# Six hot target blocks instead of four in a graph kernel's dense edge matrix

**Profile.** How to read it: one execution, slowest core, us unless ns; L and a number is a source line. 1 busy time by engine, 2 the same in 40 slices (tenths; PEclk the granted TensorE clock), 3 DMA queues, 4 the chain that set the end, 5 groups by cost and what they waited for, 6 DMA issues and landing times. The chain is left out here.

```text
span 2916.3 us, 52084 instructions
## 1 busy us (share of the span) xinstructions
PE 2338.1 (80%) x13974; PEld 2094.8 (72%) x13974; DVE 1261.8 (43%) x3577; ACT 932.4 (32%) x2684; POOL 1412.0 (48%) x1484
## 2 busy tenths in 40 slices
PE   6999689888869667776567775667765899999999
PEld 5899678887768446676366765467664799999988
DVE  6499866664443434343434443434433532111121
ACT  3688678784112240000210000300002423333322
POOL 2777677773024527777247776077773011111041
PEclk8999889999769888987788897888986699999999
DMA  2100133332349623333133333133332359999922
GB/s 75 48 3 4 33 94 104 104 104 47 79 141 342 187 91 105 105 105 104 36 104 104 104 105 95 44 105 105 105 105 49 89 199 327 325 328 326 310 80 61
DMA packets 245494, 363.30 MB, mean 125 GB/s; under 512 B 59545, under 2 KB 190594, under 8 KB 244994
## 3 DMA queue, kind: packets, MB, share of 16 engines
q1 hardware_dynamic: 175376, 194.92, 20.6%
q0 software_dynamic: 66752, 163.74, 20.2%
q10 hardware_dynamic: 3250, 3.20, 0.4%
HBM read 322.49 MB, written 38.72 MB: 124 GB/s over the span
## 5 line engine op out<-in xcount | busy, mean ns | idle before, releaser
L827 POOL DMA_INDIRECT z_or_messages<-h_rows,agg_idx x768 | 729.3, 950 | 345.2 <-issue 224.9
L858 PE MATMUL ps<-z_or_messages 128*128 128x125 f32 x3072 | 482.4, 321 | 279.0 <-DMA z_or_messages<-h_rows,agg_idx 237.9
L858 PEld LDWEIGHTS ps<-z_or_messages 128*128 128x128 f32 x3072 | 448.5, 231 | 318.0 <-issue 253.2
L800 ACT CAST agg_idx<-slots 128x4 int32 x264 | 51.7, 196 | 1033.9 <-PE ps L858 573.9
L885 DVE TENSOR_TENSOR h_features<-h_features,ps 128x250 f32 x384 | 159.2, 415 | 508.7 <-PE ps L858 461.5
L1460 POOL DMA_INDIRECT moe_room<-h_rows,moe_inverse x112 | 105.8, 945 | 555.7 <-PE ps L1550 391.9
L827 POOL DMA_INDIRECT agg_room<-h_rows,agg_idx x256 | 248.7, 972 | 96.1 <-issue 67.5
L1719 ACT ACTIVATE moe_room<-ps,moe_b 128x128 f32<-128x128 f32 x560 | 162.7, 367 | 364.9 <-PE ps L1562 364.9
L1562 PE MATMUL ps<-moe_room 128*128 128x128 f32 x2240 | 273.0, 277 | 6.7 <-DVE moe_room L1771 4.0
L1562 PEld LDWEIGHTS ps<-moe_room 128*128 128x128 f32 x2240 | 260.5, 193 | 13.4 <-issue 5.8
L608 POOL DMA_INDIRECT payloads<-pay_st,idx_st x208 | 208.5, 1002 | 117.6 <-DMA idx_st<-slot_i 61.2
(11 more groups left out here) (296 smaller groups left out, 3266.0 us busy)
## 6 DMA issues: line engine op xcount, KB each, us to landing
moe_room<-in_L_ffn_W1p_dram SPq DMA_DIRECT2D x56, 1024.0 KB, 6.9
moe_room<-in_L_ffn_W2p_dram SPq DMA_DIRECT2D x56, 1024.0 KB, 7.3
moe_room<-in_L_ffn_w_dram SPq DMA_DIRECT2D x112, 256.0 KB, 4.9
expert_out<-moe_room SPq DMA_DIRECT2D x112, 128.0 KB, 5.7
z_or_messages<-h_rows,agg_idx POOLq DMA_INDIRECT x768, 2.8
h_rows<-moe_xn SPq DMA_DIRECT2D x10, 625.0 KB
h_rows<-layer_rows SPq DMA_DIRECT2D x48, 128.0 KB, 1.7
agg_room<-h_rows,agg_idx POOLq DMA_INDIRECT x256
```

The costliest lines, as they stand in the source:

```text
L827: self.pg.nc.gpsimd.indirect_dma_start(self.G[:, k, :], None, self.pg.H, bass.IndirectOffsetOnAxis(ap=self.idx[:, k:k + 1], axis=0)).then_ ...
L858: last = nc.tensor.matmul(out[:, c, :], self.G[:, k, c * 128:(c + 1) * 128], self.S[:, k, :], start=(u == 0), stop=(u == PAIR - 1))
```

**Starting point.**

| | us |
|---|---|
| median of three runs | 2925.66 (2925.08 to 2926.45) |
| the profiled execution, its time | 2918.11 |
| its span, first to last instruction | 2916.3 |
| prepare, up to the last merge on DVE | 0 to 352.2 |
| sums by node and hot matrix, PE from its first to its last product | 364.6 to 705.4 |
| share stage on PE | 714.5 to 759.5 |
| first mixture and rows for the graph layers | 761 to 1081 |
| gathers of the three graph layers | 1087.9 to 1407.8, 1493.3 to 1813.1, 1899.2 to 2219.1 |
| second mixture | 2289 to 2916 |

**Computes.**

```python
dst = minimum(int(3125 * uniform(50000) ** 2), 99999)    # low numbers are drawn more often
x = x + L0_gnn(layernorm(x), W, bias, src, dst, edge_weight)
        # h = x @ W; agg[src] += edge_weight * h[dst]; agg + bias
x = x + L0_ffn(layernorm(x))                             # 8 experts, top 2
x = x + L1_gnn(layernorm(x), (src, dst), edge_weight)
        # h = x @ W_in + b_in; then three layers, each:
        #   pooled[src] += edge_weight * h[dst]; pooled += h
        #   hid = relu(bn(pooled @ W1 + b1)); h = relu(bn(hid @ W2 + b2))
x = x + L1_ffn(layernorm(x))                             # shared expert, 8 experts, top 2
```

**Modification.** HOT goes from 4 to 6: targets below 750 are hot, and A is 125 x 6 x 3125. A hot round becomes 16 tiles, four quads. A tile's target one-hots, now 750 columns, are split: ACT makes columns 0 to 559 (BY_ACT), DVE columns 560 to 749, in front of the source one-hots. ACT works on pairs of tiles where it worked on quads. A quad's product takes two PSUM banks, and two quads instead of three may be in flight.

To fit, buffers are shared. A now exists from the start, and prepare keeps its sorting one-hots and partial slots in it; POOL sets A to zero, the part that prepare doesn't use early and the rest when the last scatter is issued (DVE did it at the start of the node stage). The addition of the first layer's bias to X moves from DVE's start of the node stage to its end of prepare. The counting row `hot_col` is made by POOL at the start of the node stage instead of in prepare. Dense's ring of row blocks on their way to DRAM has 3 places instead of 10 (ROWS). The first mixture lends and borrows rooms: b2 and a table stand in the places of graph weights, which are loaded later (five loads, at the start of the first graph layer); its second gathered rows stand in a ring of 13. In the graph layers the hot rows come in three loads.

Counted in the same inputs, 25,242 edges are cold in 220 tiles, 14 rounds; 24,758 are hot in 216 tiles, 14 rounds of 16.

```diff
-HOT = 4
+HOT = 6
 QUAD = 4
-HR = 3 * QUAD
+HR = 4 * QUAD
+BY_ACT = 560
...
-ROWS = 10
+ROWS = 3
...
-        oh = sb("onehots", [P, EB, EJ], fp16)
+        hot_room = pg.A[:].rearrange("p d n -> p (d n)")
+        at_part = EB * EJ // 2
+        lent = at_part + PARTS * 2 * widest
+        oh = hot_room[:, 0:at_part].bitcast(fp16).rearrange("p (b j) -> p b j", b=EB)
...
-                step(g.iota(pg.hot_col[:], [[1, HOT * P]], base=0, channel_multiplier=0, **f))
...
+                g.memset(hot_room[:, lent:], 0.0).then_inc(s_zero, 1)
                 for k in range(16):
                     wiped[k].wait(pool, 16)
...
+                pool.wait_ge(s_red, 2 * UNITS)
+                g.memset(hot_room[:, 0:lent], 0.0).then_inc(s_zero, 1)
+                pool.wait_ge(s_zero, 2)
...
+                dve.wait_ge(norm.s_xn, NT)
+                dve.wait_ge(ld_w, 32)
+                v.tensor_tensor(pg.X[:], pg.X[:], bias[:].unsqueeze(1).to_broadcast([P, NT, D]),
+                                ALU.add).then_inc(s_bias, 1)
+                dve.wait_ge(s_bias, 1)
                 dve.wait_ge(s_back, 16)
                 perm.merge(step)
...
         def block_psum(q):
-            return pg.ps[0:P, 4 + q, 0:HOT * P].rearrange("p (d q) -> p d q", d=HOT)
+            b = 4 + q % 2 * 2
+            return pg.ps[0:P, b:b + 2, :].rearrange("p b (d q) -> p (b d) q", q=128)[:, 0:HOT, 0:P]
...
         def sources(dve, i, q):
             if q == 0:
                 dve.wait_ge(s_key, i + 1)
+                dve.wait_ge(s_neg, i + 1)
             dve.wait_ge(s_mm, i * Q + (q + 1))
             for k in range(q * QUAD, (q + 1) * QUAD):
+                nc.vector.tensor_scalar(T[:, k, BY_ACT:], hot_col[:, BY_ACT:], key[:, k, 2:3], 0.0,
+                                        ALU.add, ALU.is_equal)
                 nc.vector.tensor_scalar(S[:, k, :], pg.col[:, 0:P], key[:, k, 0:1], key[:, k, 1:2],
                                         ALU.is_equal, ALU.mult).then_inc(s_src, 1)
 
         def quad_product(pe, i, q):
-            pe.wait_ge(s_add, i * Q + (q + 1))
+            pe.wait_ge(s_add, i * Q + (q + Q - 1))
...
             def _(pool):
                 pg.clear_used(pool)
+                nc.gpsimd.iota(hot_col[:], [[1, HOT * P]], base=0, channel_multiplier=0,
+                               allow_small_or_imprecise_dtypes=True).then_inc(s_col, 1)
...
-                nc.vector.tensor_tensor(pg.X[:], pg.X[:], pg.bias_l0[:].unsqueeze(1).to_broadcast([P, NT, D]),
-                                        ALU.add).then_inc(s_bias, 1)
-                nc.vector.memset(pg.A[:], 0.0).then_inc(s_add, Q)
-                dve.wait_ge(s_bias, 1)
+                dve.sem_inc(s_add, Q)
```

More of the change, by code:

```diff
@@ L507, in stage_prepare @@
         W = sb("w_l0_gnn", [128, KD, D])
-        bias = pg.bias_l0
+        bias = sb("bias_l0", [P, D])
         zero = sb("zero", [128, EDGE_PAD // 2])
@@ L950, in targets @@
             act.wait_ge(s_neg, i + 1)
[L951 to L961 removed]
+            for k in range(q * QUAD, (q + 1) * QUAD, PAIR):
+                for u in range(PAIR):
+                    act.wait_ge(s_dst, i * HR + (k + u + HR - PAIR + 1))
+                    nc.scalar.activation(away[:, u, :], hot_col[:, 0:BY_ACT], ACT.Abs,
+                                         bias=key[:, k + u, 2:3]).then_inc(s_away, 1)
+                if k == q * QUAD:
+                    act.wait_ge(s_mm, i * Q + (q + 1))
+                for u in range(PAIR):
+                    act.wait_ge(s_away, i * HR + (k + u + 1))
+                    nc.scalar.activation(T[:, k + u, 0:BY_ACT], away[:, u, :], ACT.Relu, bias=pg.ones[:, 0:1],
+                                         scale=-1.0).then_inc(s_dst, 1)
         def sources(dve, i, q):
@@ L999, in _ @@
                 act.sem_inc(s_dst, HR)
+                act.wait_ge(s_col, 1)
                 def both_lists(i):
@@ L1105, in _, with load_hot_rows, stage_aggregate_features @@
                     row_stats(pg, dve, j, s_add)
-def load_hot_rows(pg, eng, dst, sem):
-    eng.dma_start(dst[:], pg.H[0:HOT * P, :].rearrange("(d p) f -> p d f", p=P)).then_inc(sem, 16)
-def stage_aggregate_features(pg, tag, acc, room, weight, src, bias, clear):
+def load_hot_rows(pg, eng, places, sem):
+    first = 0
+    for a in places:
+        n = a.shape[1] * P
+        eng.dma_start(a, pg.H[first:first + n, :].rearrange("(d p) f -> p d f", p=P)).then_inc(sem, 16)
+        first += n
+def stage_aggregate_features(pg, tag, acc, room, weight, src, bias, clear, rest, spare):
     nc = pg.nc
@@ L1119, in stage_aggregate_features, with hot_rows @@
         agg = Aggregate(pg, ctx, tag, "feature", acc, room)
-        Hh = pg.sb(f"{tag}_hot_rows", [P, HOT, D], ctx=ctx)
+        own = pg.sb(f"{tag}_hot_rows", [P, HOT - 3, D], ctx=ctx)
+        tail = room[0:P, ROUND * (D + P):ROUND * (D + P) + D].rearrange("p (d f) -> p d f", d=1)
+        places = (spare[0:P], tail, own[:])
         s_ld, s_mm, s_add, s_tick, s_zero = (pg.sem(f"{tag}_share_{n}", ctx) for n in (
             "rows", "mm", "add", "tick", "zeroed"))
+        def hot_rows(d, c):
+            at, k = (0, d) if d < KD else (1, 0) if d == KD else (2, d - KD - 1)
+            return places[at][:, k, c * 128:(c + 1) * 128]
         def product(pe, c, first, width):
@@ L1140, in _ @@
             def _(sp):
-                load_hot_rows(pg, sp, Hh, s_ld)
+                load_hot_rows(pg, sp, places, s_ld)
+                if rest is not None:
+                    rest(sp)
             @block.scalar
@@ L1276, in __init__ @@
             self.shift = sb("shift", [P, NT])
-            places, tiles = net.room[0:P, 0:wide], room[0:P, late:]
+            places, tiles = net.room[0:P, 0:wide], room[0:P, late:late + self.COLS * self.T]
         self.place1 = places.rearrange("p (n q) -> p n q", q=128)
@@ L1282, in __init__ @@
         self.top, self.best = sb("top", [P, TOP, NT]), sb("best", [P, NT])
-        self.oh, self.cum = sb("oh", [P, NX, self.COLS]), sb("cum", [P, NX, self.COLS])
+        if net:
+            table, after = NX * self.COLS, late + self.COLS * self.T
+            self.oh, self.cum = (a.rearrange("p (e n) -> p e n", e=NX) for a in (
+                room[0:P, after:after + table], net.lent[0:P, NX * D:NX * D + table]))
+        else:
+            self.oh, self.cum = (sb(n, [P, NX, self.COLS])[:] for n in ("oh", "cum"))
         self.slot_f, self.slot_i = sb("slot_f", [P, self.COLS]), sb("slot_i", [128, self.COLS], int32)
@@ L2085, in __init__ @@
         self.s_w = pg.sem("gnn_weights")
-        self.loads = 16 * (1 + 2 * self.L + len(self.NAMES) + 1)
+        self.lent = self.W[:, 2:, :, :].rearrange("p w k d -> p (w k d)")
+        self.s_rest = pg.sem("gnn_later_weights")
+        self.loads, self.rest = 16 * (2 + len(self.NAMES) + 1), 16 * (2 * self.L - 1)
     def load(self, eng):
@@ L2117, in _ @@
                     def _(pe):
+                        pe.wait_ge(net.s_rest, net.rest)
                         d.product(pe, W[:, 2 + 2 * layer, :, :], pooled, True)
```

81 lines of the change are left out of this document (40 added, 41 removed).

**After the run.** The edit saved 0.71% of the run time.

The changed kernel takes 2903.9 us, the median of four runs (2900.33 to 2906.27), against 2925.37 for the kernel before: a ratio of 0.9929 (0.9916 to 0.9941), 0.7% faster. The profiled execution has 2900.33 us, a span of 2898.5 against 2916.3: 17.8 less, where the sum had 27.4.

A forecast was written before the change was run, and what follows sets the result against it. POOL's gathers bound the graph layers; PE, then POOL, the node stage. Terms 18.7 + 51.8 + 22.5 - 120.4 = -27.4 us gave 2890.7 profiled, 2898 median; range 2882 to 2920 (8 in 10).

The forecast's parts named there:

- graph layers' gathers: Graph layers: two rounds less save 32 gathers of 1.254 us a layer, POOL staying the limit; -120.4 us in three.
- node stage, first to last product: Node stage: 14 PE-bound rounds of 27.86 us plus 2.6 us for a slower first quad; +51.8 us.
- its tail: Node stage's end up to the share stage: 1.9 us more DVE work against fewer empty loop turns, called even.
- share stage: Share stage: 300 records instead of 200 at 0.225 us each; +22.5 us.
- prepare, up to the merge: Prepare: counting row gone -0.6, early clearing +6.0, late clearing with the bias addition +13.3; +18.7 us.
- dense parts, with the ring of three: Dense parts of the graph layers: larger product within PE's spare time, row copies' stores hidden under PE; 0 us.
- The rival that makes VectorE the limit: Node stage: target parts wait out POOL's gathers, 9.5 us a round too many, 133 us more, 3031 us; chance 0.10.
- the rival that they don't: Prepare: POOL's clearings don't hold DVE up, so 13.5 us less, 2884.7 us; chance 0.15.
- The early one: Prepare: POOL's clearing of 7,086 columns from 16.1 us holds DVE's 50 one-hots; +6.0 us, possibly down to nothing.
- The late one: Prepare: POOL's clearing of 11,664 columns from 342.2 us holds owner_n +7.5 us; with the bias behind it, +13.3.
- one of the prediction's signs of being wrong: Dense parts: copies of rows further apart than 0.89 us would show the forecast wrong.
- the 12.5 us that the rival had: Dense parts: three places are too few, PE and DVE wait for stores; +12.5 us, 2910.7 us; chance 0.08.

The follow-up runs named there:

- the five executions named above: Five profiled executions of kernels with the changed kernel's prepare stage unaltered; the merge starts at 368.85 to 372.75 us.
- one branch: Changed kernel, with TensorE and VectorE walking two rounds behind the twelfth, then passing over all later spans with a single branch; 2893.16 us.
- all moves: Changed kernel with early and dense clearings moved, late clearing on ACT, bias addition earlier in 25 pieces, and a single branch behind the rounds; 2868.67 us.
- spans of two: Changed kernel, with cold rounds behind a graph layer's twelfth walked in spans of two loop turns instead of four; 2904.18 us.
- the run with the bias first: Changed kernel, with the bias addition put ahead of the owner tables; 2901.91 us (2896.16 us in a repeat with the late clearing held back).

**Why the prediction was right, and where its terms were off.**

| term | forecast | profiled | from |
|---|---|---|---|
| graph layers' gathers | -120.4 | -120.7 | three spans |
| node stage, first to last product | +51.8 | +54.4 | 395.2 against 340.8 |
| its tail | 0 | -2.2 | 6.89 against 9.13 |
| share stage | +22.5 | +22.3 | 67.39 against 45.05 |
| prepare, up to the merge | +18.7 | +20.6 | 369.11 against 348.54 |
| first mixture | 0 | -1.0 | 323.6 to 322.8, and 0.2 ahead of it |
| dense parts, with the ring of three | 0 | +8.9 | three stretches |
| sum | -27.4 | -17.8 | |

*Graph layers and share stage* were read off rows that went on as they were, in new numbers. The run with five blocks shows what the gain hangs on: whole rounds of gathers. With five blocks the cold tiles stay at 250, the costs of the larger dense matrix come and no gather goes.

*Node stage.* The step is right that TensorE sets the round, 27.87 us against 27.86. VectorE and ACT came out lower than the bounds, 18.8 against 22.2 and 22.4 against 23.9; a target part takes 0.32 us, under the 0.40 taken. The rival that makes VectorE the limit fell, and not narrowly: with 625 of 750 columns on it the round is the same, and in the changed kernel no target part lasted over 0.50 us, where the rival needed 0.75. The start cost 2.1 us where 2.6 were taken, 1.8 of them in the first four gathered tiles and not in the quad. What the step lacked is the pause before the second round, 2.5 us. Its cause was not settled: the profile shows no engine for it ("issue"), and it stands in all twelve profiles with six blocks (2.25 to 3.44 us) and in neither of the others, of before and with five blocks.

*Prepare.* The clearings hold VectorE, as forecast; the rival that they don't is refuted by moving each. The early one was mis-sized: the one-hots took 7.4 us longer instead of 6.0. The one-hot that is held was issued at 13.75 us, 1.65 ahead of the clearing's recorded start, and lasted to its end; the step had let the hold begin with the clearing. The late one came out as taken, with the owner table held. That it met this table is luck: at 342.2 us, where the step has the clearing begin, the kernel before was still at the operation ahead of it.

```profile
341.74 0.53 DVE L682 TENSOR_SCALAR later_tiles<-tile_row,starts 50x296 f32<-50x296 f32 x1
```

Where the clearing met an earlier operation (two of the five executions named above), the merge came 2.3 to 2.9 us later behind the clearing's end.

*The ring of three and the dense parts.* The ring costs nothing with 16 rounds: with five blocks and three places the stretches are those of before, and no copy waits for a store. With 14 rounds it is not quite nothing. In the changed kernel's second layer three of VectorE's copies wait for stores, 2.04, 0.90 and 0.59 us, and come further apart than 0.89 us, one of the prediction's signs of being wrong:

```profile
1908.10 0.76 DVE L2094 COPY layer_rows<-ps 128x256 f32<-128x256 f32 x2 [2.04 <-DMA h_rows<-layer_rows]
```

The copies of that layer last 23.4 us against 22.1 before, and 22.4 to 24.0 in the other runs with 14 rounds. That is 1.3 of the 12.5 us that the rival had. Why it comes with 14 rounds was not tried.

What failed most is that two rounds less cost nothing else. The step counted empty loop turns for the node stage's tail, and there they went; it didn't count them for the layers, where the loop behind the twelfth round had been full and now has two empty turns. With no turn and one branch left, the stretch is shorter than before the change. Of the 8.9 us, 3.7 lie up to the statistics, and these the runs with other spans show to be the loop's. 2.0 lie in the copies, the 1.3 above among them, and 2.9 in the dense product and its statistics (36.3, 36.3 and 36.0 us against 34.8, 35.3 and 35.6). For these 2.9 the cause stays open. TensorE's granted clock in the first 4 us of the product is 0.50 in all three layers, against 0.60, 0.50 and 0.50 before. The pause ahead of the product doesn't order the lengths: with one branch and the shortest pause, 12.5 us, it takes 35.1, 35.6 and 35.4 us, with all moves and the same pause 35.7, 35.7 and 36.2, and with spans of two and the longest pause 35.4, 35.3 and 34.7.

The median came out 5.9 us above the forecast, but the sum was further off than that. From profile to profile the gain is 17.8 us instead of 27.4, and the profiled execution 2900.3 us instead of 2890.7. The forecast of the median had added the 7.55 us by which the median stood above the profile before; now it stands only 3.6 above, and these 4.0 us are luck. The largest part of the 9.6 is the missing term of the dense parts.

The Trainium skill's page "SBUF — State Buffer", section "Who interferes with whom", parts VectorE's operations as these runs do: copies, casts and tensor_scalars can enter a two-port mode, in which they exclude GpSimd; with two memory inputs an operation contends with what reads memory and not with what only writes. The addition beside the clearing (6.83 and 9.82 us) agrees. In which mode the held tensor_scalars ran, no run shows. The same section infers that tensor_tensor leaves descriptors alone; the scatter of 6.69 us says otherwise, and the measurement decides.

**What to carry to other kernels.**

Count the gain in the unit that the bound engine works in: here whole rounds of gathers, so that four, five and six blocks don't lie on a line. When a clearing moves to an idle GpSimd, look at what VectorE does at that moment: give it a stretch in which VectorE reads PSUM (0.59 us a product, beside the clearing or not), and cut long VectorE additions between memory tiles into pieces where GpSimd issues DMAs. When a loop's count falls, look at what is left to walk through behind its last turn.

**What the runs showed of the hardware.**

Beside a clearing on GpSimd these operations of VectorE lasted to the clearing's end: tensor_scalars between memory tiles, of fp16, fp32 or int32 (2.71 to 10.58 us). These took their usual time: a tensor_tensor between memory tiles (6.83 us) or with an operand in PSUM (0.59), copies out of PSUM (0.42), the batch-norm operation (0.72). A held operation can start before the clearing's recorded start (1.65 us in the one-hots, 0.29 in the run with the bias first, 0.42 in the one with the dense clearing later) and still last to its end. A tensor_tensor of 6.82 us between memory tiles held one scatter or gather on GpSimd for 6.69 and 6.60 us; pieces of 0.41 us held none. ACT cleared 11,664 columns from a broadcast row in 9.90 us, as fast as GpSimd (9.83). A span to be passed over or an empty turn behind a loop costs some 0.5 us up to the barrier, by the means over three layers from the last gather to the statistics: 12.5 us with three spans (before; 12.8 with five blocks), 13.7 with two empty turns more, 14.9 with seven spans, 11.2 with one branch.
